# Ranks and row one-hots of the first 30 tiles as items of the schedule, expert weights loaded in pieces

## What was changed

The ranks count tokens of the same expert in earlier tiles by a running sum `seen` of the one-hots, so that they are relative to the expert and need no offset. For tiles 0 to 29 choice, ranks, places and row one-hots become items of the schedule (`choose`, `seen`, `ranks`, `places`, `hots`); for tiles 30 and 31 they are done after the last `h2`. The offset of the expert is counted in tiles and added to the tile number. The token number stands in two row one-hots for each tile (the token's row, and its tile plus one), so that one-hots of the tile are 39 wide and not 117, and there are 64 matmuls and not 32. The matmuls that set the accumulation bits of `ps_u` stand ahead of the ranks and are float32. W1 of the odd experts and W2 are loaded in 8 + 8 pieces, 13 of them as items of SyncE's schedule, three after its end; W1 of the even experts is loaded as before.

```diff
+LATE = T - 2
...
+    one = lambda what, r=0: (what, r, 0, 0)
+    end = X_BATCH * 4 + 25
+    add(DVE, 2300, end, one("choose"), x("h2", LATE - 1), x("keys", T - 1), x("prep", T - 1))
+    add(DVE, 1200, end, one("seen"), one("choose"))
+    add(PE, 900, end, one("ranks"), one("seen"), take=M)
+    add(DVE, 2000, end, one("places"), one("ranks"), free=[one("ranks")])
+    for c in range(LATE // 5):
+        add(DVE, 2000, end, one("hots", c), one("places"), x("key", T - 1, 2), x("flush", 3 * ST - 1), x("turn_qs", T - 1))
+    done = lambda Y: ("scores", 2 * FIRST[Y % ST] + 2 * (Y % ST) + 1, Y % ST, Y // ST)
+    for e in range(4):
+        add(SP, 60, X_BATCH * 4 + 20, ("load_w2", e, 0, 0), x("key", T - 1, 2), x("turn_qs", T - 1), ("kT", 1, 0, B - 1))
+    add(SP, 60, X_BATCH * 4 + 20, ("load_q_hat_room", 0, 0, 0), x("prep", T - 1))
+    add(SP, 60, X_BATCH * 4 + 21, ("load_x_room", 0, 0, 0), x("base", T - 5), x("turn_qs", T - 1))
+    add(SP, 60, X_BATCH * 4 + 21, ("load_y_room", 0, 0, 0), x("x2", T - 5), x("turn_qs", T - 1))
+    add(SP, 60, X_BATCH * 4 + 22, ("load_w2", 4, 0, 0), done(T - 2))
+    add(SP, 60, X_BATCH * 4 + 23, ("load_k_room", 0, 0, 0), done(T - 1))
+    add(SP, 60, X_BATCH * 4 + 23, ("load_w2", 5, 0, 0), done(T - 1))
+    add(SP, 60, X_BATCH * 4 + 23, ("load_w2", 6, 0, 0), x("so_turn", T - 1))
...
-        row_hot = [E[g][:].bitcast(bf16)[:, 0:G * P].rearrange("p (t n) -> p t n", n=P) for g in range(4)]
-        flat = lambda t: t[:].rearrange("p a b c -> p (a b c)")
-        tile_hot = [r[:, 0:G * 3 * MT].rearrange("p (t a n) -> p t a n", a=3, n=MT) for r in
-                    (E[4][:].bitcast(bf16), flat(Va[0]).bitcast(bf16), flat(Va1).bitcast(bf16), Kx[0][:].rearrange("p h n -> p (h n)"))]
+        rooms = [Kx[0][:].rearrange("p h n -> p (h n)"), Kx[1][:].rearrange("p h n -> p (h n)"),
+                 Va[0][:].rearrange("p a b c -> p (a b c)").bitcast(bf16), qs_tok[:].rearrange("p h n -> p (h n)")]
+        hot = [r[:, n:n + 2 * P].rearrange("p (a n) -> p a n", n=P) for r in rooms for n in range(0, r.shape[1] - 2 * P + 1, 2 * P)]
+        flat_hot = E[4][:].bitcast(bf16)[:, 0:T * MT].rearrange("p (t n) -> p t n", n=MT)
+        tile_hot = [flat_hot[:, g * G:(g + 1) * G] for g in range(4)]
...
+            def load_w1(e, half):
+                sp.dma_start(W1[:, e, half], a["L0_ffn_W1"][e][half * P:(half + 1) * P]).then_inc(s_big, 16)
+
+            def load_w2(e):
+                sp.dma_start(W2[:, e], a["L0_ffn_W2"][e].rearrange("(k p) n -> p k n", p=P)).then_inc(s_big, 16)
...
+                if what == "load_w2":
+                    if r == 0:
+                        sp.wait_ge(ev("key_ps"), 3 * T)
+                        sp.wait_ge(ev("qs_split"), T)
+                        sp.wait_ge(ev("k_turned"), 2 * B)
+                        for i in range(2):
+                            sp.wait_ge(s_qx[i], 16 * (T // 2))
+                    if r == 4:
+                        sp.wait_ge(ev("s_ps"), 2 * len(PAIRS) * (B - 1) + 2 * last_pair(ST - 2) + 2)
+                    if r == 5:
+                        sp.wait_ge(ev("s_ps"), 2 * len(PAIRS) * B)
+                    if r == 6:
+                        sp.wait_ge(ev("so_ps"), T)
+                    load_w2(r)
+                if what == "load_q_hat_room":
+                    sp.wait_ge(ev("qs_split"), T)
+                    load_w1(5, 0)
+                    load_w1(5, 1)
+                if what == "load_x_room":
+                    sp.wait_ge(ev("base"), T - 4)
+                    load_w1(1, 0)
+                if what == "load_y_room":
+                    sp.wait_ge(ev("x2"), T - 4)
+                    load_w1(3, 0)
+                if what == "load_k_room":
+                    sp.wait_ge(ev("s_ps"), 2 * len(PAIRS) * B)
+                    load_w1(7, 0)
+                    load_w1(7, 1)
...
-            for e in range(1, NE, 2):
-                sp.dma_start(W1[:, e], a["L0_ffn_W1"][e].rearrange("(k p) n -> p k n", p=P)).then_inc(s_big, 16)
-            for e in range(NE):
-                sp.dma_start(W2[:, e], a["L0_ffn_W2"][e].rearrange("(k p) n -> p k n", p=P)).then_inc(s_big, 16)
+            load_w1(1, 1)
+            load_w1(3, 1)
+            load_w2(7)
...
+            def ranks(dst, lo, hi):
+                of = lambda ap: ap[:, lo:hi].rearrange("p t e -> p (t e)")
+                pe.matmul(dst, behind[:], of(onehot), start=True, stop=False, skip_group_check=True)
+                return pe.matmul(dst, ones[:], of(seen), start=False, stop=True, skip_group_check=True)
...
+                if what == "ranks":
+                    dst = take("ranks", 0, 0, 0)
+                    pe.wait_ge(ev("seen"), 1)
+                    ranks(dst[:, 0:LATE * NE], 0, LATE).then_inc(ev("ranks"), 1)
...
-            pe.wait_ge(ev("onehot"), 1)
-            oh = onehot[:].rearrange("p t e -> p (t e)")
-            pe.matmul(ps_u[0][:, 0:T * NE], upper[:], oh, start=True, stop=True)
-            pe.matmul(ps_u[0][:, 512:512 + T * NE], ones[:], oh, start=True, stop=True).then_inc(ev("ranks"), 1)
+            for i in range(N_BUFS[U]):
+                for half in range(2):
+                    mm = pe.matmul(ps_u[i][:, half * HID:(half + 1) * HID], identf[:], E[3][:, 0:HID], start=True, stop=True)
+            mm.then_inc(ev("bits_set"), 1)
+            pe.wait_ge(ev("late_seen"), 1)
+            ranks(ps_m[0][:, 0:(T - LATE) * NE], LATE, T)
+            pe.matmul(ps_m[0][:, 64:64 + NE], ones[:], seen[:, T - 1], start=True, stop=True, skip_group_check=True).then_inc(ev("late_ranks"), 1)
 
             for g in range(4):
                 pe.wait_ge(ev("hot"), g + 1)
-                for t in range(G):
-                    mm = pe.matmul(ps_o[:, 0:3 * MT], row_hot[g][:, t], tile_hot[g][:, t].rearrange("p a n -> p (a n)"),
-                                   start=(g == 0 and t == 0), stop=(g == 3 and t == G - 1))
+                for t in range(g * G, (g + 1) * G):
+                    for n in range(2):
+                        mm = pe.matmul((ps_o, ps_m[1])[n][:, 0:MT], hot[t][:, n], flat_hot[:, t], start=(t == 0), stop=(t == T - 1), skip_group_check=True)
             mm.then_inc(ev("ids_ps"), 1)
             pe.wait_ge(ev("places"), 1)
-            for i in range(N_BUFS[U]):
-                for half in range(2):
-                    mm = pe.matmul(ps_u[i][:, half * HID:(half + 1) * HID], identb[:], Kx[0][:].rearrange("p h n -> p (h n)")[:, 0:HID], start=True, stop=True)
-            mm.then_inc(ev("bits_set"), 1)
-            pe.wait_ge(s_big, (NE + NE // 2 + NE) * 16)
+            pe.wait_ge(s_big, (NE + NE + NE) * 16)
...
+            def choose(lo, hi):
+                n = hi - lo
+                te = lambda ap: ap[:, lo:hi].rearrange("p (t e) -> p t e", e=1).to_broadcast([P, n, NE])
+                of = lambda ap: ap[:, lo:hi]
+                dve.wait_ge(ev("h2"), hi)
+                own.link(dve.tensor_reduce(out=of(best), in_=of(logits), axis=AX.X, op=ALU.max))
+                own.link(tt(of(first_e), of(logits), te(best), ALU.is_ge))
+                own.link(tt(of(first_e), of(first_e), count_e[:].rearrange("p (a e) -> p a e", a=1).to_broadcast([P, n, NE]), ALU.mult))
+                own.link(dve.tensor_reduce(out=of(best), in_=of(first_e), axis=AX.X, op=ALU.max))
+                own.link(tt(of(onehot), of(first_e), te(best), ALU.is_equal))
+
+            def places(lo, hi, ranks):
+                of = lambda ap: ap[:, lo:hi]
+                own.link(tt(of(first_e), ranks.rearrange("p (t e) -> p t e", e=NE), of(onehot), ALU.mult))
+                own.link(dve.tensor_reduce(out=of(placef), in_=of(first_e), axis=AX.X, op=ALU.add))
+                own.link(dve.tensor_copy(of(place), of(placef)))
+                ts(split_i[:, 0, lo:hi], of(place), P - 1, None, ALU.bitwise_and)
+                own.link(ts(split_i[:, 1, lo:hi], of(place), P.bit_length() - 1, None, ALU.arith_shift_right))
+                dve.tensor_copy(of(place_row), split_i[:, 0, lo:hi])
+                own.link(dve.tensor_copy(of(place_tile), split_i[:, 1, lo:hi]))
+
+            def row_hots(lo, hi):
+                for t in range(lo, hi):
+                    for n, value in ((0, token[:]), (1, float(t + 1))):
+                        i = ts(hot[t][:, n], row_no[:], place_row[:, t:t + 1], value, ALU.is_equal, ALU.mult)
+                return i
+
+            def route_step(what, c):
+                if what == "choose":
+                    dve.wait_ge(ev("q_hat"), T)
+                    dve.wait_ge(ev("qs_split"), T)
+                    choose(0, LATE)
+                if what == "seen":
+                    for e in range(NE):
+                        i = dve.tensor_tensor_scan(seen[:, 0:LATE, e], ones[:, 0:LATE], onehot[:, 0:LATE, e], 0.0, ALU.mult, ALU.add)
+                    i.then_inc(ev("seen"), 1)
+                if what == "places":
+                    i, rd, _, after = turn("ranks", 0, 0, 0)
```

(85 more changed lines are left out.)

## The computation

```python
x = x + cross_attention(layernorm(x), ctx)
x2 = y + out @ Wo + bo                # y = layernorm(x), out = gated causal attention
h2 = rmsnorm(x2, ln2_w)
top1 = argmax(h2 @ Wr + br)           # one expert of 8 for each of 4096 tokens
u = h2 @ W1[top1] + b1[top1]          # 256 x 1024
y = (u[:512] * sigmoid(u[512:])) @ W2[top1] + b2[top1]    # 512 x 256
out = x + x2 + y                      # x as it entered the layer
```

## The kernel as it stood

| what | value |
| --- | --- |
| time, median of 3 runs | 1079.43 us (1079.25 to 1085.1) |
| profiled execution, its own time | 1081.88 us |
| profiled execution, span | 1080.1 us |
| TensorE busy | 942.6 us (87%) |
| VectorE busy | 706.4 us (65%) |
| ScalarE busy | 588.0 us (54%) |
| GpSimd busy | 545.4 us (51%) |
| mean granted TensorE clock | 0.949 |
| last `h2` written | 807.87 us |
| first matmul of the expert stage | 837.33 us |

### Profiler output for the unedited kernel

How to read it: one execution, slowest core, us unless ns; L and a number is a source line. 1 busy time by engine, 2 the same in 40 slices (tenths; PEclk the granted TensorE clock), 3 DMA queues, 4 the chain that set the end, 5 groups by cost and what they waited for, 6 DMA issues and landing times. The chain is left out here.

```text
span 1080.1 us, 21304 instructions
## 1 busy us (share of the span) xinstructions
PE 942.6 (87%) x6758; PEld 529.5 (49%) x6759; DVE 706.4 (65%) x1850; ACT 588.0 (54%) x817; POOL 545.4 (51%) x760
## 2 busy tenths in 40 slices
PE   3677899899998999999899999899753999999995
PEld 2454455454455555555455545453221565666663
DVE  2768798778788987778887878675026344444442
ACT  1344566677766777766787777567641222222220
POOL 3146656565576666576566646566110244344341
PEclk9698899999999999999999999899885999999998
DMA  8422425434354424424343434642609122222210
GB/s 222 84 59 50 98 52 102 75 65 91 67 88 83 95 48 92 84 49 85 61 88 79 77 69 91 147 104 50 214 24 327 49 66 70 68 63 68 73 63 30
DMA packets 194168, 93.74 MB, mean 87 GB/s; under 512 B 158048, under 2 KB 187104, under 8 KB 194048
## 3 DMA queue, kind: packets, MB, share of 16 engines
q1 hardware_dynamic: 181600, 65.86, 28.9%
q0 software_dynamic: 4992, 15.34, 4.5%
q10 hardware_dynamic: 7488, 11.40, 3.4%
HBM read 41.07 MB, written 13.76 MB: 51 GB/s over the span
## 5 line engine op out<-in xcount | busy, mean ns | idle before, releaser
L1000 ACT ACTIVATE E<-ps_u 128x1024 f32<-128x1024 f32 (+1 forms) x384 | 370.5, 988 | 108.3 <-PE ps_u L854 59.0
L869 PE MATMUL ps_o<-E,Va 128*32 128x512 f32 x1152 | 154.9, 609 | 22.3 <-ACT E L1000 15.1
L1208 DVE TENSOR_REDUCE mx<-ps_m 128x3 f32<-128x462 f32 x192 | 109.9, 580 | 52.7 <-PE ps_m L786 51.0
L940 PE MATMUL ps_u<-W,E 128*128 x312 | 142.3, 600 | 0.6 <-DVE E L1417 0.6
L736 PE MATMUL ps_m<-b 128*128 128x256 f32 (+1 forms) x384 | 123.8, 447 | 8.6 <-DVE b L1339 4.0
L854 PE MATMUL ps_u<-W 97*128 97x512 bf16 x396 | 119.5, 389 | 3.9 <-issue 1.9
L615 POOL TENSOR_TENSOR h_rs<-safe_h_rs,minus_half 128x20 f32<-128x20 f32 x32 | 117.3, 3665 | 2.7
L985 ACT ACTIVATE ps_u<-b 128x1024 f32 x39 | 40.0, 1028 | 122.1 <-DVE E L1428 95.0
L662 POOL TENSOR_SCALAR_AFFINE_SELECT E<-E 128x1024 f32<-128x1024 f32 x64 | 73.9, 1156 | 60.7 <-ACT E L1000 60.4
L736 PEld LDWEIGHTS ps_m<-b 128*128 128x128 f32 x384 | 70.3, 197 | 41.6 <-issue 11.1
L940 PEld LDWEIGHTS ps_u<-W,E 128*128 128x128 f32 x312 | 57.0, 193 | 58.0 <-issue 58.0
(11 more groups left out here) (198 smaller groups left out, 1706.5 us busy)
## 6 DMA issues: line engine op xcount, KB each, us to landing
b<-in_b ACTq DMA_DIRECT2D x8, 640.0 KB, 10.4
W<-in_x SPq DMA_DIRECT2D x32, 128.0 KB, 2.9
b<-in_xT SPq DMA_DIRECT2D x32, 128.0 KB, 2.6
token_rows<-base SPq DMA_DIRECT2D x32, 128.0 KB, 1.7
token_rows<-h SPq DMA_DIRECT2D x32, 128.0 KB, 2.0
W<-in_L_ffn_W ACTq DMA_DIRECT2D x8, 512.0 KB, 4.2
W<-in_L_ffn_W SPq DMA_DIRECT2D x4, 1024.0 KB, 9.7
W<-in_L_ffn_W SPq DMA_DIRECT2D x8, 512.0 KB, 10.9
```

The lines of the kernel that those rows point to most:

```text
L869: mm = pe.matmul(ps_o[32 * g:32 * g + 32, :], Va[b % 2][:, i, g], E[e][:, (g % 2) * 512:(g % 2) * 512 + 512], start=(r == FIRST[n]), stop= ...
L940: mm = pe.matmul(dst, xT[i][:, k * P:(k + 1) * P], w, start=False, stop=(k == 1), skip_group_check=True)
L1000: act.activation(E[e][:, 0:width], ps_u[i][:, 0:width], ACT.Exp).then_inc(rd, 1)
L1208: dve.tensor_reduce(out=mx[:, 3 * c:3 * c + n], in_=src, axis=AX.X, op=ALU.max).then_inc(rd, 1)
```

## A guess before measuring

Only the serial stretch from last `h2` to first expert matmul was taken to give time: 3.6 us from sorting plus 1.1 from the gather, less about 1 in the schedule, net -4 us: 1075.0 us, range 1069.5 to 1080.5.

## On the chip

The edit saved 1.2% of the run time.

| | before | after |
| --- | --- | --- |
| time, median (lowest to highest) | 1080.56 us (1079.25 to 1085.1), 4 runs | 1066.95 us (1065.64 to 1070.14), 4 runs |
| ratio, 95% interval | 1 | 0.9879 (0.9841 to 0.9918) |
| profiled execution, span | 1080.1 us | 1064.7 us |
| mean granted clock | 0.949 | 0.963 |
| last `h2` ends | 807.87 us | 805.00 us |

What follows compares the result with a forecast made beforehand.

Steps and rivals of the forecast that it cites:

- this stretch: Last layer-norm row (`h2`, 807.87 us) to first expert matmul (837.33): only this serial stretch can give time.
- 64 narrow matmuls at 7.8 us: One-hot matmuls of the sorting: priced from eight in 0.97 us, mostly weight load at half clock; TensorE the limit, to 825.2.
- The float32 matmuls that set the accumulation bits: TensorE ahead of the ranks: eight float32 entries of `bits_set`, 5.9 us from about 805, so to 810.9.
- the six rank entries: TensorE after `bits_set`: six entries at 0.25 us each, ending at 812.4.
- The VectorE steps between ranks and first tile one-hots: After the ranks: offset and places 2.5 us, four row one-hots 0.9, three wide steps 1.1, first tile one-hot 0.5, to 817.4.
- The clock: Sorting after the last `h2`: if `bits_set` raises the clock, the net gain of 4 us grows to up to 10.
- The first gather: After the row numbers: landed in 4.4 us beside weight loads, fastest 3.3, so 1.1 us more gain.
- The cost in the schedule: Tile 30: one-hots ahead of its reads may stall TensorE, which works in order, by about 1 us.
- early loads that delay stores: Last two tiles: loads delay stores and transposes, with one-hot chunks delaying VectorE, 10 us in all: about 1085 us.

## Afterwards

### Why the prediction was wrong

Forecast were 1075.0 us with a range of 1069.5 to 1080.5 and a gain of about 4 us; measured were 1066.95 us and a gain of 13.6 us, outside the range on the fast side.

**The main cause of the gain.** Between the last `h2` and the first expert matmul there were 29.5 us and are now 17.2. Two things ended almost together there: the sorting with its gather, which landed at 835.66 us, and the arrival of 8 MB of expert weights, whose last packets moved at about 834.4 us. The change shortened both. With the weight loads put back at the end the sorting stayed short, TensorE waited 18.9 us for the weights, and the kernel took 1.002 times the time of the kernel before; with the early loads alone it took 1.0001 times. Only together do they give 0.9879 (and 0.9899 and 0.9925 in two variants that keep both, run beside the two with one each). Which part of the new sorting gives how much was not tried. That this stretch is what bounds the change was forecast, and it held.

**The step that failed: 64 narrow matmuls at 7.8 us.** The prediction took the row of 8 matmuls in 0.97 us, called it mostly weight load, and so charged the same 0.12 us to each of the 64 narrower ones. They took 2.2 us. At the same granted clock of 0.50 and with 128x128 bf16 weights of their own, matmuls over 117 moving columns started 96 ns apart and those over 39 columns 32 ns: a third of the columns, a third of the time. The weight loads, shown at 0.10 to 0.15 us each, overlap. The row itself held the clue, since 117 columns at 1.2 GHz are 97.5 ns and 8 of them 0.78 us of the 0.97. The Trainium skill, "TensorE: Matmul & The Clock Gate", section "Back-to-back issue gap", puts the isolated gap between matmuls at the low clock, in ns, at the number of columns divided by 1.2. These rows agree, though each matmul here has a weight load of its own (32.5 ns for 39 columns, 97.5 for 117). The term was 5.6 us too long, and made TensorE the limit of a part that VectorE limits: in the changed kernel VectorE steps follow one another without a gap from 812.03 to the row numbers at 816.10, and the last of the 64 matmuls ends at 814.8.

**Smaller terms of the sorting.** The float32 matmuls that set the accumulation bits ended 2.0 us after the last `h2` and not 3.0, and the six rank entries took 0.6 us and not 1.5, since the clock had risen during the former (0.52 from 804 to 805 us, 1.00 from 805 on). The VectorE steps between ranks and first tile one-hots were sized at 5.0 us and took 5.0. Together with the matmul term the sorting took 11.1 us where 18.4 were forecast.

**The clock.** The prediction held open that the float32 matmuls raise the clock, with a gain of up to 10 us. They did raise it, from 0.50 to 1.00 at 805 us, but with them put behind the row numbers the sorting took 11.5 us and not 11.1. The raised clock reached only the ranks: it fell again (0.89 from 811 to 812 us, 0.50 from 812) during the 5.0 us in which TensorE waited for VectorE, and the 64 one-hot matmuls ran at 0.50 either way.

**The first gather.** Forecast 1.1 us quicker without the weight loads beside it. From the row numbers to the first expert matmul it went from 7.2 to 6.1 us, so the size held, but the gather gave only 0.8 of it (4.39 us from issue to landing, then 3.60); the rest is the pause between its landing and TensorE's next matmul (0.36 us, then 0.04). The prediction priced the early loads at this alone. By the run in which all of them went back to the end their worth, once the sorting is short, is the 12.9 us by which the first expert matmul follows the row numbers later (19.0 against 6.1).

**The cost in the schedule.** About 1 us was forecast. From the `h2` of tile 28 to that of tile 31 the four traces with one-hots in the schedule took 63.1 to 66.1 us and the two without 59.3 and 61.1, so 2 us at least. In the changed kernel ScalarE had the gate of tile 30 ready at 780.33 us (779.86 + 0.47), VectorE was in the row one-hots and took it at 781.91, and TensorE, which works in order, had its output projection 0.5 us after that. With the loads at the end the stretch is as long (63.1), so the early loads are not the reason, and VectorE's new items remain. That the one-hots and no other new item are the reason was not tried alone. The prediction also named early loads that delay stores as a way to a slower kernel: from 760 to 800 us stores of token rows landed a median 5.1 to 5.3 us after their issue (before 2.5 to 3.0), yet with the early loads alone the same stretch took 59.3 us, not longer than before.

**A term that was missing.** The change also takes 51.5 KB out of the start-up loads, and with that list a lead of 2 to 3 us stands at tile 3 (192.0 to 192.3 us in three traces, 194.3 to 195.0 in the three with the long list). The prediction said that only the stretch before the first expert matmul can give time, and didn't look at the start. How much of this lead reaches the end is open: with the long list put back the kernel took 0.9925 times the time of the kernel before, and the interval overlaps that of the changed kernel.

With the measured terms in place of the guessed ones (12.2 us gained from `h2` to the first expert matmul, 2 or more lost in the schedule) the sum is about 10, and 12 to 13 if the 2 to 3 at the start reach the end; measured were 13.6.

### What to carry to other kernels

When two long things run side by side up to the same point, look for when each of them ends: a wait is put down to the last one, and the other may be a microsecond behind, so that shortening either alone gives nothing. Price short matmuls by their moving columns at the granted clock, and check a measured row against that before calling it weight load. Work moved into idle time of an engine still delays what stands behind it in program order.

### What the runs showed of the hardware

64 pairs of a 128x128 bf16 weight load and a matmul over 39 columns started about 32 ns apart with the granted clock at 0.50, though each weight load is shown as 0.11 us long; the pairs over 117 columns started 96 ns apart. The clock was at 1.00 from 807 to 810 us and at 0.50 when these matmuls began at 812.57, after about 5 us in which TensorE did nothing. The same kernel before, over 25 runs of one session, took from 1072.25 to 1085.25 us, and its profiled execution lay 5 us behind at tile 28 of 32, where another kernel had run the same code; a lead of that size in one trace is no evidence. After the last packets of the weights' queue it took 1.2 to 1.5 us until TensorE, which waited for nothing else, went on (830.25 to 830.50, then 831.74 us).
